# Sharing per-partition maxima across the partitions by a product with ones on TensorE, in place of POOL's exchange, in a two-layer graph kernel

## The chip, the cores and the metric

The kernel runs on one core of a Trainium2 chip. The metric is the device time of one execution in microseconds (us). The engines are named as the profile names them: PE is TensorE (PEld is its weight loads), DVE is VectorE, ACT is ScalarE, POOL is GpSimd, SP is SyncE, which here only issues DMAs.

## The reference

```python
# N = 4096 rows, D = 512 features, adj a 4096x4096 matrix of zeros and ones
h = relu(layernorm(x))
q = h @ Wq.T + bq;  k = key @ Wk.T + bk;  v = value @ Wv.T + bv
scores = (q @ k.T) / sqrt(N)
s = scores * adj;   s = where(abs(s) < 1e-5, -1e9, s)
x1 = x + (softmax(s) @ v) @ Wm.T + bm
h2 = relu(layernorm(x1))
out = x1 + adj @ (h2 @ weight) + bias
```

## The kernel before

Every large product takes its operands as pairs of 16-bit numbers, an upper and a lower part, and sums three products of the parts. Before a 32-bit operand is split, it is multiplied by a power of two that keeps it in the range of f16. That power comes from a maximum over the whole operand: DVE reduces along the rows and leaves one value for each of the 128 partitions in a column of `mx`; an exchange over the partitions gives `gmx`, the same value in all partitions; `powers_below` makes the power of two from it in four small steps on DVE.

There are four such exchanges, all `partition_all_reduce` with a maximum on POOL. Columns 0 and 1 bound the folded weight Wq.T Wk and its bias (L559), column 4 the folded weight Wv.T Wm.T (L569), columns 2 and 3 keys and values (L573), column 5 the weight of the second layer (L584, far later in the kernel).

**The first stage** works on 8 groups of 512 rows (`NG` = 8 groups of `GT` = 4 tiles). It begins with the folding of the weights (`weight_item` on PE, its copies on ACT at L895). Then, for each group k:

- SP (`group_loads`) loads 1 MB of x, 1 MB of key and 1 MB of value. The value buffer is single: the load of group k waits until ACT has scanned group k-1. It stores the queries of group k-3 (`store_queries`, 1 MB), which waits for POOL's `q_lo`. SP's queue is in order, so what stands behind a store waits with it.
- DVE (`query_step(k)`): the row terms of group k-1 (`row_terms`, L1128), the statistics of group k (`layernorm`, up to `var_made` at L1113), the lower part of h of group k-1 (`lower_h`, L1140), the scales of the normalisation (`norm_scales`, up to `rs_made` at L1122), the maximum of the keys (`scans`, L1134). The order of `lower_h` and `norm_scales` is the other one for k = 1.
- ACT, in an order written out by hand: the upper part of h of group k-1 (`upper_h`, L905), the scan of the values of group k (`bound_values`, L879), then the four blocks of the query of group k-2 (`query(k-2, o)`: L913 empties the PSUM bank 4+o with scale and bias into one of the two buffers of `q32`, L918 makes the upper part), with `root(k)` (L869) after the first block and `normalise(k)` (L874) after the second. Two query blocks stand behind each other after `normalise`.
- PE: `turn_x(k)` transposes x (L682), then `query_products(k-1)` makes four blocks of 12 matmuls into banks 4 to 7 (L670). After the last group it transposes four key tiles (L697), makes the products of the last query group, and transposes four more key tiles.
- POOL (`lower_queries(k)`): four lower parts of the query (L565). A `q32` buffer comes free for ACT only when POOL has made the lower part of what it held: `query(k, o)` waits for the `q_lo` of block o-2.

POOL works in order. The exchange of column 4 stands between `lower_queries(0)` and `lower_queries(1)`, that of columns 2 and 3 between `lower_queries(5)` and `lower_queries(6)`.

After the queries, ACT splits key tiles (L946) and the first group of values (`split_upper(0)`, L952), DVE makes the lower parts (L1223, L1228), SP turns the split values by DMA (L378), and PE makes the products of the values (L731) among the first row block of scores (L751). From there on the attention over 32 row blocks (L751, L740) and the second layer (L801, L825) follow.

Of the kernel before, what the change touches and what calls it, by code (L numbers as in the profile page):

```python
# [26 lines left out]
ALU = mybir.AluOpType  # L27
# [6 lines left out]
P = 128  # L34
# [48 lines left out]
def program(nc, x, adj, key, value, wq, bq, wk, bk, wv, bv, wm, bm, w1, b1, out):  # L83
    from contextlib import ExitStack
    ctx = ExitStack()
    with ctx:
# [116 lines left out]
        def bank(n):  # L203
# [7 lines left out]
        weight_product, weight_evacuated = sem("weight_product"), sem("weight_evacuated")  # L211
        maxima_made, maxima_shared, dve_own, scales_made = sem("maxima_made"), sem("maxima_shared"), sem("dve_own"), sem("scales_made")
        weight_hi, weight_lo, rs_made = sem("weight_hi"), sem("weight_lo"), sem("rs_made")
        w2_scanned, w2_scaled, w1_scanned, w1_scaled, w1_hi, w1_lo, dve_weights = [sem(n) for n in (
            "w2_scanned", "w2_scaled", "w1_scanned", "w1_scaled", "w1_hi", "w1_lo", "dve_weights")]

# [336 lines left out]
        def _(pool):  # L553
# [3 lines left out]
                               pattern=[[-1, P]], channel_multiplier=1).then_inc(ident_made, 1)  # L557
            pool.wait_ge(maxima_made, 1)
            pool.partition_all_reduce(gmx[:, 0:2], mx[:, 0:2], P, RMAX).then_inc(maxima_shared, 1)  # L559


            def lower_queries(k):
                for o in range(DB):
                    pool.wait_ge(q_hi, DB * k + o + 1)
                    pool.tensor_tensor(qst[k % 2][:, :, 1, o, :], q32[:, o % 2, :].rearrange("p (s n) -> p s n", s=GT),  # L565
                                       qst[k % 2][:, :, 0, o, :], ALU.subtract).then_inc(q_lo, 1)
            lower_queries(0)
            pool.wait_ge(w2_scanned, 1)
            pool.partition_all_reduce(gmx[:, 4:5], mx[:, 4:5], P, RMAX).then_inc(maxima_shared, 1)  # L569
            for k in range(1, NG):  # L570
                if k == NG - 2:
                    pool.wait_ge(maxima_made, 2)
                    pool.partition_all_reduce(gmx[:, 2:4], mx[:, 2:4], P, RMAX).then_inc(maxima_shared, 1)  # L573
                lower_queries(k)
# [8 lines left out]
            pool.wait_ge(w1_scanned, 1)  # L583
            pool.partition_all_reduce(gmx[:, 5:6], mx[:, 5:6], P, RMAX).then_inc(maxima_shared, 1)  # L584
            add_bias(NT - 1)
# [17 lines left out]
        def _(pe):  # L603
# [40 lines left out]
            for a in range(DB):  # L644
# [4 lines left out]
                weight_item(turned)  # L649
            pe.wait_ge(weight_evacuated, item[0])  # L650
            for d in range(DB):
                weight_item(product(lambda a: wv_s[:, a, d * P:(d + 1) * P], lambda a: wmT[:, a, :]))
# [3 lines left out]
            pe.wait_ge(weight_evacuated, item[0])  # L656

            def query_products(k):
                pe.wait_ge(h_hi, GT * (k + 1))
                pe.wait_ge(h_lo, GT * (k + 1))  # L660
                if k == 0:
                    pe.wait_ge(weight_hi, 1)
                    pe.wait_ge(weight_lo, 1)
                for o in range(DB):
                    if k:
                        pe.wait_ge(q32_made, DB * k + o - 3)
                    n = 0
                    for lh, rh in ((0, 0), (0, 1), (1, 0)):
                        for a in range(DB):
                            last = pe.matmul(bank(4 + o), mhl[:, a, lh, o * P:(o + 1) * P], hT[k % 2][:, rh, a, :],  # L670
                                             start=(n == 0), stop=(n == 3 * DB - 1))
                            n += 1
                    last.then_inc(q_product, 1)
# [189 lines left out]
        def _(act):  # L863
# [94 lines left out]
            act.wait_ge(scales_made, 2)  # L958
            act.wait_ge(weight_lo, 2)
            act.wait_ge(q_product, DB * (NG - 1))  # L960
# [114 lines left out]
        def _(dve):  # L1075
# [61 lines left out]
            def lower_h(g):  # L1137
                for s in range(GT):
                    dve.wait_ge(h_hi, GT * idx(g) + s + 1)
                    dve.scalar_tensor_tensor(hT[g[1]][:, 1, :, s * P:(s + 1) * P], bank(s).rearrange("p (a n) -> p a n", a=DB), 0.0,  # L1140
                                             hT[g[1]][:, 0, :, s * P:(s + 1) * P], ALU.max, ALU.subtract).then_inc(h_lo, 1)

            layernorm((0, 0), own.base + own.k)
            norm_scales((0, 0))
# [4 lines left out]
            dve.tensor_reduce(mx[:, 1:2], cs[:, 0:DB], AX_X, ALU.max, apply_absolute_value=True).then_inc(maxima_made, 1)  # L1149
            dve.wait_ge(maxima_shared, 1)  # L1150

# [29 lines left out]
            for k in range(1, NG):  # L1181
                query_step(k)
                if k == 2:
                    dve.wait_ge(weight_evacuated, 15)
                    dve.wait_ge(wvm_in, 48)
                    wch.mark(dve.tensor_tensor(b2_b[:], b2_b[:], bm_b, ALU.add))
                    dve.tensor_reduce(mx[:, 4:5], w232, AX_XY, ALU.max, apply_absolute_value=True).then_inc(w2_scanned, 1)
                if k == 4:
                    dve.wait_ge(maxima_shared, 2)
                    powers_below(wch, 4, 5, G_W2)  # L1190
                    dve.tensor_copy(fl[:, 7:8], fl[:, 4:5]).then_inc(w2_scaled, 1)
# [3 lines left out]
            dve.tensor_reduce(mx[:, 2:4], kmx[:], AX_X, ALU.max).then_inc(maxima_made, 1)  # L1195
            row_terms(group(NG - 1))
            dve.wait_ge(weight_hi, 2)
            dve.scalar_tensor_tensor(w2hl[:, :, 1, :], w232, col(G_W2), w2hl[:, :, 0, :], ALU.mult, ALU.subtract).then_inc(weight_lo, 1)
            lower_h(group(NG - 1))
            dve.wait_ge(maxima_shared, 3)  # L1200
            powers_below(own, 2, 4, G_K)
# [114 lines left out]
            def attention_step(s, c):  # L1316
# [51 lines left out]
                else:  # L1368
# [6 lines left out]
                    lower_h2(NT - 2)  # L1375
                    dve.wait_ge(maxima_shared, 4)
                    powers_below(wch, 5, 6, G_W1)
# [101 lines left out]
```

## Time and profile before

| what | value |
|---|---|
| median of 3 runs | 2147.74 us (2147.1 to 2149.09) |
| the profiled execution, its own time | 2148.0 us |
| its span, first to last instruction | 2146.2 us |
| PE busy | 2107.9 us, 98% of the span |
| DVE, ACT, POOL busy | 1338.7, 722.1, 223.7 us |
| mean granted TensorE clock | 0.994 of full speed |
| the chain that ended last | PE 91%, ACT 3%, DMA 3%, issue 2%, DVE 1%, POOL 0% |

The span lies 1.8 us inside the execution's own time. The chain is followed back from the last instruction, at each step to what released it; "issue" in it is time in which an engine waited for nothing that the profile shows.

### The profile page before, as it was taken

What the parts mean: (1) busy time and instruction counts of PE and PEld (TensorE: products, weight loads), DVE (VectorE), ACT (ScalarE), POOL (GpSimd) and SP (SyncE); (2) the same over time, 40 slices, a digit from 0 to 9 for tenths busy, and PEclk for the clock granted to TensorE, in tenths of its full rate; (3) what the DMA queues carried; (4) which work ended last, traced back from release to release, by engine and by line L of the source; (5) the groups of instructions that cost most, each with busy time, mean ns of one, the idle gap of its engine ahead of it and who ended that gap; (6) DMA issues with size and microseconds to landing.
All of it is one profiled execution on the core that took longest, in us unless ns stands there. A gap on an engine that the chain in (4) does not pass through costs nothing.

```text
span 2146.2 us, 25158 instructions
## 1 busy us (share of the span) xinstructions
PE 2107.9 (98%) x9736; PEld 971.1 (45%) x9736; DVE 1338.7 (62%) x1744; ACT 722.1 (34%) x922; POOL 223.7 (10%) x107
## 2 busy tenths in 40 slices
PE   8897999999999999999999999999999999999999
PEld 5444444444444444444444444444444444444444
DVE  3784567767766766676676667677664555555552
ACT  3784344443343344334334434433441100000000
POOL 0231000000000000000000000000000023333331
PEclk9999999999999999999999999999999999999999
DMA  5675637455455535645554554564556799999992
GB/s 201 245 249 163 177 79 191 103 133 157 122 124 135 152 103 134 171 105 132 140 139 114 132 164 103 132 160 118 125 131 242 193 269 268 261 260 266 266 267 60
DMA packets 532012, 358.72 MB, mean 167 GB/s; under 512 B 471808, under 2 KB 471808, under 8 KB 523776
## 3 DMA queue, kind: packets, MB, share of 16 engines
q1 hardware_dynamic: 531968, 358.14, 61.0%
q8 instruction: 27, 0.44, 0.1%
q14 instruction: 17, 0.14, 0.0%
HBM read 207.10 MB, written 33.55 MB: 112 GB/s over the span
## 4 chain that ended last, share of the span: by engine, by line
PE 91%; ACT 3%; DMA 3%; issue 2%; DVE 1%; POOL 0%; SPq 0%; ACTq 0%; POOLq 0%
PE ps L740 31%; PE ps L751 30%; PE ps L825 21%; PE ps L801 4%; PE ps L731 3%; DMA work_region<-in_L_gnn_value_dram 1%; PE ps L617 1%; DMA work_region<-work_region 1%; PE ps L624 1%; ACT work_region L913 1%; DVE work_region L1228 0%; ACT work_region L879 0%; ACT work_region L952 0%; ACT work_region L918 0%; POOL work_region L565 0%
## 5 line engine op out<-in xcount | busy, mean ns | idle before, releaser
L751 PE MATMUL ps<-key_region,work_region 128*128 128x512 f16 x3072 | 671.8, 380 | 0.4 <-DMA work_region<-q_scr 0.4
L740 PE MATMUL ps<-value_region,work_region 128*128 128x512 f16 x3072 | 669.8, 380 | 2.3 <-DMA work_region<-work_region 2.3
L740 PEld LDWEIGHTS ps<-value_region,work_region 128*128 128x128 f16 x3072 | 301.0, 98 | 366.1 <-issue 5.0
L751 PEld LDWEIGHTS ps<-key_region,work_region 128*128 128x128 f16 x3072 | 300.8, 98 | 363.8 <-issue 1.9
L825 PE MATMUL ps<-key_region,value_region 128*128 128x512 f16 x2048 | 442.2, 379 | 0.0
L825 PEld LDWEIGHTS ps<-key_region,value_region 128*128 128x128 bf16 x2048 | 200.4, 98 | 241.6
L1282 DVE SCALAR_TENSOR_TENSOR work_region<-ps,r_s,work_region 128x512 f32<-128x512 f32 x256 | 190.0, 750 | 191.7 <-PE ps L751 191.7
L974 ACT ACTIVATE work_region<-work_region 128x1024 f32<-128x1024 f32 x128 | 135.2, 1056 | 406.5 <-DVE work_region L1250 391.6
L1256 DVE TENSOR_TENSOR work_region<-work_region 128x1024 f16<-128x1024 f32 x128 | 156.3, 1222 | 114.0 <-ACT work_region L992 114.0
L980 ACT ACTIVATE work_region<-work_region,nbias,sc 128x1024 f32<-128x1024 f32 x128 | 158.1, 1235 | 86.8 <-DVE nbias L1276 86.8
L579 POOL TENSOR_TENSOR work_region<-work_region,b_b 128x512 f32<-128x512 f32 x32 | 44.9, 1405 | 1360.7 <-DMA work_region<-in_x_dram 1349.9
L590 POOL TENSOR_TENSOR work_region<-work_region 128x512 f32<-128x512 f32 x32 | 135.7, 4241 | 367.1 <-DMA work_region<-x_scr 367.1
L992 ACT CAST work_region<-work_region 128x1024 f16<-128x1024 f32 x128 | 133.6, 1045 | 108.1 <-DMA work_region<-work_region 103.5
L1250 DVE TENSOR_TENSOR work_region<-work_region 128x1024 f32<-128x1024 f32 x128 | 167.2, 1306 | 4.4
L1252 DVE TENSOR_REDUCE rmax<-work_region 128x1 f32<-128x1024 f32 x128 | 156.2, 1220 | 4.4
L1410 DVE SCALAR_TENSOR_TENSOR work_region<-ps,sc,work_region 128x512 f32<-128x512 f32 x32 | 24.0, 751 | 214.3 <-PE ps L825 214.3
L1402 DVE SCALAR_TENSOR_TENSOR work_region<-work_region 128x4096 bf16<-128x4096 f32 x32 | 141.6, 4425 | 4.0
L1248 DVE TENSOR_SCALAR work_region<-work_region,sc 128x1024 f32<-128x1024 f32 x128 | 121.2, 947 | 0.3 <-ACT work_region L974 0.3
L731 PE MATMUL ps<-work_region 128*128 128x512 f16 x384 | 85.8, 379 | 1.6 <-DMA work_region<-work_region 1.6
L1292 DVE SCALAR_TENSOR_TENSOR work_region<-ps,linv,work_region 128x512 f32<-128x512 f32 x32 | 24.0, 751 | 86.0 <-PE ps L740 86.0
L997 ACT ACTIVATE work_region<-work_region 128x512 f16<-128x512 f32 x32 | 20.1, 629 | 168.9 <-DVE work_region L1310 168.9
L1400 DVE CAST work_region<-work_region 128x4096 bf16<-128x4096 f32 x32 | 73.1, 2285 | 0.0
(130 smaller groups left out, 1101.5 us busy)
## 6 DMA issues: line engine op xcount, KB each, us to landing
work_region<-in_adj_dram SPq DMA_DIRECT2D x64, 2048.0 KB, 8.2
work_region<-in_L_gnn_value_dram SPq DMA_DIRECT2D x12, 1024.0 KB, 8.6
work_region<-in_x_dram SPq DMA_DIRECT2D x8, 1024.0 KB, 8.0
value_region<-in_L_gnn_key_dram SPq DMA_DIRECT2D x8, 1024.0 KB, 10.6
q_scr<-work_region SPq DMA_DIRECT2D x8, 1024.0 KB, 5.3
work_region<-q_scr SPq DMA_DIRECT2D x32, 256.0 KB, 8.0
work_region<-in_x_dram SPq DMA_DIRECT2D x32, 256.0 KB, 3.8
x_scr<-work_region SPq DMA_DIRECT2D x32, 256.0 KB, 2.3
```

The lines of the kernel that those rows point to most:

```text
L590: pool.tensor_tensor(x1_in[b], x1_in[b], b1_b, ALU.add).then_inc(x1b_made, 1)
L731: last = pe.matmul(value_bank(v), value_T[TURNED_TO[g]][:, lh, v % GT, a, :], w2hl[:, a, rh, :], start=(n == 0), stop=(n == 3 * DB - 1))
L740: last = pe.matmul(bank(6 + b), pT[m][:, lh * (SC // P) + k, :], VV[:, (SC // P) * m + k, rh, :], start=(m == 0 and k == 0 and i == 0), st ...
L751: last = pe.matmul(bank(n % 4), qT[s[1]][:, lh, a, :], KT[:, rh, a, n * D:(n + 1) * D], start=(i == 0), stop=(i == 3 * DB - 1))
L825: last = pe.matmul(bank(b % 2), aT[:, b, m, :], SUP[:, m, h, :], start=(m == 0 and h == 0), stop=(m == NT - 1 and h == 1))
L974: act.activation(sizes, T[:, n * SC:(n + 1) * SC], ACT.Abs).then_inc(abs_made, 1)
L980: act.activation(chunk, chunk, ACT.Exp, bias=nbias[:, 2:3], scale=col(I_G), accum_out=rsum[:, n:n + 1]).then_inc(exp_made, 1)
L1250: dve.tensor_tensor(wide, wide, sizes, ALU.add).then_inc(scores_masked, 1)
L1252: dve.tensor_reduce(rmax[:, m:m + 1], wide, AX_X, ALU.max).then_inc(max_chunk, 1)
L1256: dve.tensor_tensor(phl[:, m % 2, 1, :], T[:, m * SC:(m + 1) * SC], phl[:, m % 2, 0, :], ALU.subtract).then_inc(p_lo, 1)
L1282: dve.scalar_tensor_tensor(chunk, bank(n % 4), r_s[:, bass.ds(t, 1)], chunk, ALU.add, ALU.mult).then_inc(scores_scaled, 1)
L1402: dve.scalar_tensor_tensor(unequal, tt[b], 0.0, a_bf[:, b, :], ALU.add, ALU.not_equal, accum_out=miss[:, bass.ds(t, 1)]).then_inc(adj_comp ...
```

## The change

The first three exchanges leave POOL. In their place PE multiplies the 128x128 matrix `ones` (f32, all 1) by the columns of `mx`, which puts the sum of the 128 partial maxima into every partition of PSUM bank 7, and DVE copies it from there to `gmx`. The sum lies between the maximum and 128 times the maximum, so the power of two made from it is equal or smaller. The exchange of column 5 stays on POOL, with a semaphore of its own.

Bank 7 is also the bank of query block 3. So PE waits, ahead of a later product of maxima, until all blocks of the query group before have been emptied (`q32_made` up to `DB*k`), and it starts block 3 only when DVE has copied the maxima (`maxima_copied`). The product for column 4 stands at the head of `query_products(2)`, that for columns 2 and 3 at the head of `query_products(6)`. DVE makes the power of column 4 after `query_step(3)` instead of after `query_step(4)`; the copy of columns 2 and 3 stands after the row terms of the last group, ahead of the lower part of the folded value weight.

```diff
@@ semaphores
+        maxima_copied, w1_shared = sem("maxima_copied"), sem("w1_shared")
@@ POOL
-            pool.wait_ge(maxima_made, 1)
-            pool.partition_all_reduce(gmx[:, 0:2], mx[:, 0:2], P, RMAX).then_inc(maxima_shared, 1)
...
-            lower_queries(0)
-            pool.wait_ge(w2_scanned, 1)
-            pool.partition_all_reduce(gmx[:, 4:5], mx[:, 4:5], P, RMAX).then_inc(maxima_shared, 1)
-            for k in range(1, NG):
-                if k == NG - 2:
-                    pool.wait_ge(maxima_made, 2)
-                    pool.partition_all_reduce(gmx[:, 2:4], mx[:, 2:4], P, RMAX).then_inc(maxima_shared, 1)
+            for k in range(NG):
                 lower_queries(k)
@@ PE, after the transposes of Wm and their wait for weight_evacuated
+            def share_maxima(first, last):
+
+                pe.matmul(bank(7)[:, 0:last - first], ones[:], mx[:, first:last], start=True, stop=True).then_inc(maxima_shared, 1)
+            pe.wait_ge(maxima_made, 1)
+            share_maxima(0, 2)
@@ PE, query_products(k)
+            SHARED_AT = {2: (2, (4, 5)), NG - 2: (3, (2, 4))}
...
+                if k in SHARED_AT:
+                    pe.wait_ge(maxima_made, SHARED_AT[k][0])
+                    pe.wait_ge(q32_made, DB * k)
+                    share_maxima(*SHARED_AT[k][1])
                 for o in range(DB):
                     if k:
                         pe.wait_ge(q32_made, DB * k + o - 3)
+                    if o == DB - 1 and k in (0, *SHARED_AT):
+                        pe.wait_ge(maxima_copied, SHARED_AT[k][0] if k else 1)
@@ ACT, ahead of the first key tiles
             act.wait_ge(scales_made, 2)
-            act.wait_ge(weight_lo, 2)
@@ DVE
+            def copy_maxima(first, last, n):
+                dve.wait_ge(maxima_shared, n)
+                dve.tensor_copy(gmx[:, first:last], bank(7)[:, 0:last - first]).then_inc(maxima_copied, 1)
+                dve.wait_ge(maxima_copied, n)
+
...
-            dve.wait_ge(maxima_shared, 1)
+            copy_maxima(0, 2, 1)
...
-                if k == 4:
-                    dve.wait_ge(maxima_shared, 2)
+                if k == 3:
+                    copy_maxima(4, 5, 2)
                     powers_below(wch, 4, 5, G_W2)
...
             row_terms(group(NG - 1))
+            copy_maxima(2, 4, 3)
             dve.wait_ge(weight_hi, 2)
...
-            dve.wait_ge(maxima_shared, 3)
             powers_below(own, 2, 4, G_K)
```

## Rows read from the trace of the kernel before

**Rows 1.** The page's head: the span, and each engine's busy time.
```profile
span 2146.2 us, 25158 instructions
PE 2107.9 (98%) x9736; PEld 971.1 (45%) x9736; DVE 1338.7 (62%) x1744; ACT 722.1 (34%) x922; POOL 223.7 (10%) x107
```

**Rows 2.** The chain by time (start us, us, what), 0 to 330 us.
```profile
76.92 5.88 issue
82.81 0.38 POOL gmx L569
83.25 9.82 issue
...
100.96 12.23 DMA work_region<-in_L_gnn_value_dram
```

**Rows 3.** ACT's timeline around column 4's exchange (start, us, line, [idle before <-releaser]).
```profile
84.38 2.93 ACT L874 ACTIVATE work_region<-work_region,mean_rs,rs 128x512 f32<-128x512 f32 x4 [1.35 <-DVE mean_rs L1122]
94.34 0.78 ACT L913 ACTIVATE work_region<-ps,cq,sc 128x512 f32<-128x512 f32 x1 [7.03 <-POOL work_region L565]
...
97.00 2.05 ACT L905 ACTIVATE work_region<-ps 128x512 f16<-128x512 f32 x4
...
113.21 1.91 ACT L879 ACTIVATE work_region<-work_region 128x2048 f32<-128x2048 f32 x1 [1.94 <-DMA work_region<-in_L_gnn_value_dram]
```

**Rows 4.** ACT's timeline around the exchange of columns 2 and 3.
```profile
150.09 0.77 ACT L913 ACTIVATE work_region<-ps,cq,sc 128x512 f32<-128x512 f32 x1
...
170.59 0.78 ACT L913 ACTIVATE work_region<-ps,cq,sc 128x512 f32<-128x512 f32 x1 [14.36 <-POOL work_region L565]
...
181.00 2.42 ACT L946 ACTIVATE key_region<-ps,sc 128x512 f16<-128x512 f32 x4
183.29 2.02 ACT L952 ACTIVATE work_region<-work_region,sc 128x2048 f16<-128x2048 f32 x1
```

**Rows 5.** PE's timeline, the same columns.
```profile
34.13 17.43 PE L617 MATMUL ps<-key_region 128*128 128x512 f32 x40 [0.67 <-ACT key_region L895]
...
85.33 2.68 PE L682 MATMUL ps<-ident,work_region 128*128 128x128 f32 x16 [1.69 <-ACT work_region L874]
...
149.41 10.52 PE L670 MATMUL ps<-key_region,work_region 128*128 128x512 f16 x48
159.77 1.91 PE L697 MATMUL ps<-ident,value_region 128*128 128x128 f32 x16
```

**Rows 6.** Line 635, f32 matmuls of one column: duration ns min/median/max, first and last start.
```profile
L635 PEld LDWEIGHTS ps<-bcol,key_region x32: 190/192/337, 23.4 to 28.2; 128*128 128x128 f32 x32
L635 PE MATMUL ps<-bcol,key_region x32: 167/250/353, 23.8 to 28.2; 128*128 128x1 f32 x32
```

**Rows 7.** Timelines of DVE and ACT around the first exchange.
```profile
33.41 0.21 DVE L1152 TENSOR_SCALAR sc<-gmx 128x1 f32<-128x1 f32 x1 [0.55 <-POOL gmx L559]
...
51.60 0.58 ACT L895 COPY b_b<-ps 128x512 f32<-128x512 f32 x1 [1.25 <-PE ps L617]
```

**Rows 8.** DVE's timeline around the other two exchanges.
```profile
81.38 2.48 DVE L1140 SCALAR_TENSOR_TENSOR key_region<-ps,key_region 128x512 f16<-128x512 f32 x4
...
84.26 2.28 DVE L1134 TENSOR_REDUCE kmx<-value_region 128x1 f32<-128x2048 f32 x1
87.34 0.69 DVE L1128 SCALAR_TENSOR_TENSOR work_region<-work_region 128x512 bf16<-128x512 f32 x1 [0.80 <-ACT work_region L874]
...
92.71 0.17 DVE L1113 TENSOR_SCALAR mv<-mv 128x4 f32<-128x4 f32 x1
...
148.13 0.17 DVE L1195 TENSOR_REDUCE mx<-kmx 128x2 f32<-128x16 f32 x1
...
152.31 3.23 DVE L1198 SCALAR_TENSOR_TENSOR work_region<-key_region,sc,work_region 128x2048 f16<-128x2048 f32 x1
```

**Rows 9.** Busy time by stretch: PE, PEld, DVE, ACT, POOL, granted clock, DMA share, GB/s.
```profile
95.00:104.00 9.00, 5.35 (x24) 2.27 (x24) 3.93 (x8) 8.87 (x17) 3.96 (x5) 1.00 0.52 146
162.00:172.00 10.00, 5.45 (x25) 2.30 (x24) 0.00 (x0) 1.38 (x3) 2.26 (x2) 0.87 0.34 147
```

More of the change, by code:

```diff
@@ L212, in program @@
         maxima_made, maxima_shared, dve_own, scales_made = sem("maxima_made"), sem("maxima_shared"), sem("dve_own"), sem("scales_made")
+        maxima_copied, w1_shared = sem("maxima_copied"), sem("w1_shared")
         weight_hi, weight_lo, rs_made = sem("weight_hi"), sem("weight_lo"), sem("rs_made")
-        w2_scanned, w2_scaled, w1_scanned, w1_scaled, w1_hi, w1_lo, dve_weights = [sem(n) for n in (
-            "w2_scanned", "w2_scaled", "w1_scanned", "w1_scaled", "w1_hi", "w1_lo", "dve_weights")]
+        w2_scaled, w1_scanned, w1_scaled, w1_hi, w1_lo, dve_weights = [sem(n) for n in (
+            "w2_scaled", "w1_scanned", "w1_scaled", "w1_hi", "w1_lo", "dve_weights")]
         x_loaded = [sem(f"x_loaded{b}") for b in range(2)]
@@ L583, in _ @@
             pool.wait_ge(w1_scanned, 1)
-            pool.partition_all_reduce(gmx[:, 5:6], mx[:, 5:6], P, RMAX).then_inc(maxima_shared, 1)
+            pool.partition_all_reduce(gmx[:, 5:6], mx[:, 5:6], P, RMAX).then_inc(w1_shared, 1)
             add_bias(NT - 1)
@@ L1186, in _ @@
                     wch.mark(dve.tensor_tensor(b2_b[:], b2_b[:], bm_b, ALU.add))
-                    dve.tensor_reduce(mx[:, 4:5], w232, AX_XY, ALU.max, apply_absolute_value=True).then_inc(w2_scanned, 1)
-                if k == 4:
-                    dve.wait_ge(maxima_shared, 2)
+                    dve.tensor_reduce(mx[:, 4:5], w232, AX_XY, ALU.max, apply_absolute_value=True).then_inc(maxima_made, 1)
+                if k == 3:
+                    copy_maxima(4, 5, 2)
                     powers_below(wch, 4, 5, G_W2)
@@ L1375, in attention_step @@
                     lower_h2(NT - 2)
-                    dve.wait_ge(maxima_shared, 4)
+                    dve.wait_ge(w1_shared, 1)
                     powers_below(wch, 5, 6, G_W1)
```

## The prediction, made before the changed kernel was run

> **What bounds the kernel now.** I read the page's head first. PE is busy for 98% of the span [rows 1], so over most of the kernel nothing but PE's own work can move the end. The change touches only the first 190 us, and there the question is another one: when does PE's closed run of products begin? What comes after about 225 us is a run of fixed length, so each microsecond by which the first stage ends earlier should come off the whole.
>
> The second view was the chain in order of time over the first 330 us. It passes through POOL twice, and both times POOL does almost nothing there. Ahead of the exchange of column 4 stand 5.88 us of "issue", the exchange itself takes 0.38, and 9.82 us of "issue" follow before POOL's next ordinary instruction; the exchange of columns 2 and 3 repeats the pattern, the second of two, with gaps of 5.76 and 9.50 us [rows 2]. So an exchange that stands between ordinary POOL work costs about 16 us, of which its own 0.4 is the least. The first exchange (L559) shows nothing of this, since POOL idles there from its last work of the setup until the queries come.
>
> The third view was ACT's timeline, since ACT is what POOL releases. In round 3 ACT ends `normalise` at 87.3 and stands 7.03 us for POOL's lower part before the third query block; at the end of the stage it stands 14.36 us [rows 3, 4]. These 21.4 us are the most that the change can give. The rest of the working asks what is late next once POOL no longer is.
>
> **The change part by part.** All sums are made against the profiled execution, 2148.0 us (span 2146.2 and 1.8 around it). It lies 0.3 us above the median of the runs, which is nothing here.
>
> *First product (columns 0 and 1).* Its maxima are ready at about 32.9, while PE comes to this place at 34.13, after the wait for ACT's copies [rows 5]. The trace has no single matmul with an f32 weight load and two columns. The nearest rows are L635's: 0.19 + 0.17 = 0.36 us at least, 0.34 + 0.35 = 0.69 at most [rows 6]. I take 0.5 until the result can be read and 0.2 for DVE's copy, as DVE's other small operations take (0.21 for L1152 [rows 7]), with 0.1 for the two handovers: DVE goes on at 34.9 instead of 33.41, 1.5 late. That delay goes through the scale, `mhl` and the second normalisation to ACT's copies of the last weight items. There ACT waits 1.25 us for PE at 51.60 [rows 7], with two copies of 0.5 ahead of it, so all but some 0.2 is covered; PE's own chain is late by the product it now holds, 0.36 to 0.69. Together +0.4 us, bounds +0.15 and +0.9 (the latter if the cover were not there in full). All later times of the stage move by it, so it is booked once.
>
> *Exchange of column 4: what goes.* Without it POOL has its lower parts ready 1.2 us after ACT's upper parts, as in all other rounds. ACT's two query blocks after `normalise` then start at 87.3 instead of 94.34. From there to `upper_h(3)` they take 97.00 - 94.34 = 2.66 us, so `upper_h(3)` comes at 89.9 instead of 97.00: 7.1 us earlier [rows 3].
>
> *What comes in its place.* PE has x turned at 88.0 (85.33 + 2.68 [rows 5]). Before it could go on at once; now it waits until block 3 of group 1 has been emptied. By ACT's new times that is 87.3 + 1.3 + 0.8 = 89.4, then 0.5 for the product: the four blocks start at 89.9, 1.9 us late, and end at 100.4. ACT wants the first at about 94 and the last at about 101, so this lies beside ACT's work, by less than 1 us for the last block. The wait that costs is DVE's. DVE stands in `copy_maxima` from 86.6 (84.26 + 2.28, end of the key scan [rows 8]) until 89.9, copies, makes the powers in five small operations of 0.2 us, and begins the row terms of group 3 at 91.1 instead of 87.34: 3.8 us late. Queued behind them are the statistics of group 4 (`var_made`, 92.9 before, now 96.7), `lower_h(3)` (2.48 us) and the scales of the normalisation (three operations, 0.6 us), so `rs_made` comes at 99.7 [rows 8]. ACT, without the delay, would be at `normalise(4)` at 89.9 + 2.05 + 2.0 + 2 x 1.4 = 96.8. It stands 2.9 us, ends `normalise(4)` at 102.6, the two query blocks at 105.3 and `upper_h(4)` at 107.3.
>
> *What gives part of it back.* In round 5 ACT already waits 1.94 us for the load of the values [rows 3], so the loads decide next. SP can issue x and key of round 5 when the row terms of group 3 are made (87.34 + 2.5 + 3.8 = 93.7) and value at about 95, after the scan of round 4 (93.9) and two issues, against 100.96 before. With the 12.23 us that this load took from issue to landing [rows 2] it lands at 107.3. So the scan of round 5 starts at 107.3 instead of 113.21, whether by ACT or by the load: 5.9 us earlier. In round 6 the query store is issued only some 4 us earlier and so lies closer to the value load; up to 1 us may be lost there. I book 5.5 us. The bounds are 7.0 (the whole of ACT's wait) and 3.5 (DVE's delay is not made good: 7.1 - 2.9, less 0.7 for loads that collide).
>
> *Moving the powers of column 4 from round 4 to round 3* is in the sum above. The wait of ACT for `weight_lo` costs nothing either way: DVE makes it before the `scales_made` for which ACT waits in the same place.
>
> *Exchange of columns 2 and 3.* I write the times as they were before, all shifted equally by the first gain. POOL's gap goes, and ACT would reach the first key tiles some 10 us earlier. But during that gap PE was ahead, and now PE is the one that is late. The maxima are ready at 148.3 [rows 8]. Group 5's last block is emptied at 150.09 + 0.77 = 150.9 [rows 4]; with 0.5 for the product, `query_products(6)` begins at 151.4 instead of 149.41. It takes 10.5 us, to 161.9; four key tiles take 1.8, to 163.7; the last query group takes another 10.5, to 174.2 [rows 5]. ACT follows the last block: two operations, 1.4 us, to 175.7. DVE isn't in the way: its copy waits for 151.9 but DVE is in the row terms until 152.3, and then 3.2 for L1198, 2.5 for `lower_h(7)` and 2 for the scales put it at about 160.3, ahead of PE and ACT. So the key tiles 4 to 7 begin on ACT at 175.7 instead of 181.00, and `split_upper(0)` at 178.0 instead of 183.29 [rows 4]: 5.3 us. From there DVE's lower part, the turning by DMA and the products of the values follow one another in latency and move along. Bounds: 4 (the key tiles and ACT's last blocks fit less well, 0.7 for a longer product and 0.6 for PE's restart), and 6.5 (if the modelled 1.9 + 10.5 us of PE hide another microsecond of slack).
>
> *The sum*: 5.5 + 5.3 - 0.4 = 10.4 us, so 2148.0 - 10.4 = 2137.6; I say 2137.5.
>
> *A rule weighed against the rows.* The trace shows 5.8 to 5.9 us ahead of an exchange and 9.5 to 9.8 behind it [rows 2]. The Trainium skill (GPSIMD Engine Reference, Instruction dispatch) says that the first call of freshly loaded POOL code pays about 6 us that no instruction shows. By that alone, an estimate from its figure, an exchange costs 6.4 us, the first gain would be 6.3 before losses and the second still PE's 5.3, so the sum would be about 9.5; the trace agrees on the front gap and shows more behind, and the trace decides.
>
> **The rivals.**
>
> *Both gains in full.* If PE isn't the next in line at the end (the key tiles and the last group overlap what I take in a row), ACT's 10 us come through, and if DVE's delay is swallowed the first gain is 7.0: 2148.0 - 10.1 - 7.0 + 0.4 = 2131.3. Against it: two query groups of 10.5 us can't overlap on one engine. Chance 0.07.
>
> *The loads take the first gain.* Value, x, key and the query store come closer together. If the value load then takes 15 to 16 us instead of 12.23, ACT waits 3.5 more and the first gain is 2: 2148.0 - 2 - 5.3 + 0.4 = 2141.1. For it: ACT waits for this load already. Against it: the 12.23 us [rows 2] were taken with x and key issued right ahead of the value load, and so will the new ones be. Chance 0.14.
>
> *The gaps aren't the exchange's.* If POOL's 16 us came from something else in its queue, they stay, and each of three places pays 0.4 us for a product and copy that are slower than 0.38: 2149.2. Against it: over 32 lower parts (L565) only the two behind an exchange start after "issue" of this size. The Trainium skill (GPSIMD Engine Reference, Engine selection) gives a reduction along the partitions to POOL, which for the bare operation the rows bear out: 0.38 us [rows 2] against 0.36 to 0.69 [rows 6] and a copy. Chance 0.04.
>
> *Slower: PE's clock falls at the new waits.* Ahead of both later products PE now stands 1.4 to 2 us. If the granted clock fell to the lower of its two levels (1.2 instead of 2.4 GHz) at both, each of the two query groups behind would take 21 instead of 10.5 us: 2148.0 - 10.4 + 21 = 2158.6. It decides once more than 10.4 us of PE time on the path runs doubled, that is one whole group. For it: after PE's stand of 4.6 us near 167 the clock was 0.87 [rows 9]. Against it: after the stand of 2 us before 95.17 it was 1.00 over 95 to 104 [rows 9]. Chance 0.03.
>
> **How the numbers follow.** The forecast has 0.72; its own range, from the bounds of its terms, is 2148.0 - 7.0 - 6.5 + 0.15 = 2134.7 to 2148.0 - 3.5 - 4 + 0.9 = 2141.4. To hold 8 in 10 it must take in part of the cases beside it: 2133 to 2142. A measurement of this kernel can tell about 0.2% (4.3 us) from no change, so faster begins below 2143.4: 0.72 + 0.07 + 0.14 = 0.93 faster, 0.04 the same, 0.03 slower.
>
> **What the changed kernel's profile would show.** POOL's two gaps gone, and the lower parts 0.2 to 5 us behind one another throughout. A DVE stand of about 3.3 us before the copy of column 4, and ACT's wait for `rs_made` of nearly 3 us in round 4. The scan of round 5 at about 107.7 instead of 113.2. PE in one run of products from `query_products(6)` to the key tiles 4 to 7, with no wait over 1 us, and `split_upper(0)` near 173 (183.3 - 5.5 - 5.3 + 0.4). From 330 us on the same lengths as before. The prediction is wrong if ACT's `split_upper(0)` comes before 169 or after 177, if ACT waits for values by more than 3 us in a round after the fifth, or if the granted clock of PE lies under 0.9 between the two later products.

## The result, and the profile after

The changed kernel takes 2132.22 us, the median of 4 runs (2131.45 to 2132.96), beside 2147.42 for the kernel before (4 runs, 2144.08 to 2149.09). The ratio is 0.9931 with a 95% interval of 0.9914 to 0.9948, so it is faster by 0.5 to 0.9%. That is the forecast way, but more of it: 15.2 us between the medians where 10.4 were forecast, and 0.8 us below the lower end of the range.

The profiled execution takes 2132.96 us by its own time, against 2148.0 for the profiled one of before: 15.04 less. The page's head, the counterpart of [rows 1]:

```profile
span 2131.1 us, 25162 instructions
PE 2104.8 (99%) x9742; PEld 971.4 (46%) x9742; DVE 1336.2 (63%) x1747; ACT 723.0 (34%) x922; POOL 225.5 (11%) x104
```

POOL's timeline (start, us, line; in brackets the idle time before and what ended it) around the place where the exchange of column 4 stood. The 5.88 and 9.82 us of [rows 2] are gone; each lower part comes when ACT has made its upper part:

```profile
75.62 1.39 POOL L563 TENSOR_TENSOR work_region<-work_region 128x512 f16<-128x512 f32 x1 [0.17 <-ACT work_region L924]
80.79 1.16 POOL L563 TENSOR_TENSOR work_region<-work_region 128x512 f16<-128x512 f32 x1 [3.78 <-ACT work_region L924]
83.61 1.15 POOL L563 TENSOR_TENSOR work_region<-work_region 128x512 f16<-128x512 f32 x1 [1.66 <-ACT work_region L924]
89.34 1.16 POOL L563 TENSOR_TENSOR work_region<-work_region 128x512 f16<-128x512 f32 x1 [4.58 <-ACT work_region L924]
```

ACT's timeline, the counterpart of [rows 3, 4]. The stand of 7.03 us is no longer there (87.85 follows 85.01 at once; the 1.49 us ahead of 85.01 were 1.35 before). In round 4 ACT now stands 1.19 and 1.49 us for DVE, and 0.81 for PE. At 113.21 it used to wait for values; now the scan begins at 108.39 with no wait. The first split of values begins at 171.59 instead of 183.29:

```profile
85.01 2.93 ACT L880 ACTIVATE work_region<-work_region,mean_rs,rs 128x512 f32<-128x512 f32 x4 [1.49 <-DVE mean_rs L1127]
87.85 0.76 ACT L919 ACTIVATE work_region<-ps,cq,sc 128x512 f32<-128x512 f32 x1
...
90.50 2.05 ACT L911 ACTIVATE work_region<-ps 128x512 f16<-128x512 f32 x4
...
95.25 0.78 ACT L919 ACTIVATE work_region<-ps,cq,sc 128x512 f32<-128x512 f32 x1 [0.81 <-PE ps L676]
...
97.97 0.20 ACT L875 ACTIVATE rs<-mv 128x4 f32<-128x4 f32 x1 [1.19 <-DVE mv L1118]
...
100.99 2.93 ACT L880 ACTIVATE work_region<-work_region,mean_rs,rs 128x512 f32<-128x512 f32 x4 [1.49 <-DVE mean_rs L1127]
...
108.39 1.93 ACT L885 ACTIVATE work_region<-work_region 128x2048 f32<-128x2048 f32 x1
...
135.20 1.91 ACT L885 ACTIVATE work_region<-work_region 128x2048 f32<-128x2048 f32 x1
...
167.96 0.78 ACT L919 ACTIVATE work_region<-ps,cq,sc 128x512 f32<-128x512 f32 x1 [1.16 <-PE ps L676]
...
171.59 2.02 ACT L958 ACTIVATE work_region<-work_region,sc 128x2048 f16<-128x2048 f32 x1
```

PE's timeline, the counterpart of [rows 5]. L646 is the new product. From 145.30 on PE runs without a stand through both last query groups and eight key tiles, and ACT follows it (it stands 1.16 us before most blocks, as at 167.96 above):

```profile
34.16 0.38 PE L646 MATMUL ps<-mx,ones 128*128 128x2 f32 x2 [0.68 <-ACT key_region L901]
...
90.08 0.56 PE L646 MATMUL ps<-mx,ones 128*128 128x1 f32 x2 [0.97 <-ACT work_region L919]
90.50 12.48 PE L676 MATMUL ps<-key_region,work_region 128*128 128x512 f16 x48
...
145.08 0.35 PE L646 MATMUL ps<-mx,ones 128*128 128x2 f32 x2 [1.43 <-ACT work_region L919]
145.30 10.52 PE L676 MATMUL ps<-key_region,work_region 128*128 128x512 f16 x48
155.65 1.91 PE L703 MATMUL ps<-ident,value_region 128*128 128x128 f32 x16
157.40 10.52 PE L676 MATMUL ps<-work_region 128*128 128x512 f16 x48
```

DVE's copy of column 4, the row that answers to [rows 8]. It waited 3.50 us:

```profile
90.68 0.16 DVE L1150 COPY gmx<-ps 128x1 f32<-128x1 f32 x1 [3.50 <-PE ps L646]
```

### The profile page after: what moved, and what is told of

The parts are those of the page before. It is cut to its first block, busy times and chain, and to the rows that moved or that the text cites. A ratio compares the mean times of both kernels' runs of the same rounds, so it can differ in the third digit from the quotient of the medians.

```text
span 2131.1 us, 25162 instructions
## 1 busy us (share of the span) xinstructions
PE 2104.8 (99%) x9742; PEld 971.4 (46%) x9742; DVE 1336.2 (63%) x1747; ACT 723.0 (34%) x922; POOL 225.5 (11%) x104
## 4 chain that ended last, share of the span: by engine, by line
PE 93%; DMA 2%; DVE 2%; ACT 2%; issue 1%; POOL 0%; SPq 0%; ACTq 0%
PE ps L746 31%; PE ps L757 30%; PE ps L831 21%; PE ps L807 4%; PE ps L737 3%; DMA work_region<-in_L_gnn_value_dram 1%; PE ps L676 1%; PE ps L609 1%; PE ps L616 1%; DMA work_region<-work_region 1%; PE ps L703 0%; ACT work_region L958 0%; DVE work_region L1238 0%; ACT work_region L880 0%; ACT work_region L919 0%
```

## Where the microseconds are: one table over all profiles

For each profile the times of four events were read from the timelines: POOL's first lower part (where the rounds with queries begin), the value scan of round 7, the first split of values, and the first product of probabilities with values in the attention. Then come two stretches, from that product to the second layer's first product, and from the start of the last matmul to the end of the span. The last column is the median of the timed runs in us; (1) marks a single execution.

| kernel | first lower part | scan 7 | first split | attention product | to second layer | last matmul to end | median |
|---|---|---|---|---|---|---|---|
| before | 68.2 | 141.1 | 183.3 | 329.8 | 1286.3 | 5.4 | 2147.4 |
| before_again | 68.2 | 140.8 | 183.6 | 329.8 | 1284.6 | 5.4 | 2146.3 (1) |
| first_only | 67.9 | 139.1 | 181.6 | 327.4 | 1284.6 | 5.9 | 2145.8 |
| two_exchanges | 65.6 | 138.3 | 181.2 | 326.8 | 1286.3 | 5.5 | 2146.4 |
| col4_only | 68.5 | 135.1 | 177.6 | 323.5 | 1286.3 | 5.9 | 2140.8 |
| cols23_only | 67.6 | 139.6 | 176.0 | 320.6 | 1284.6 | 6.2 | 2139.0 |
| changed | 68.6 | 135.2 | 171.6 | 317.3 | 1284.6 | 4.5 | 2132.2 |
| after_again | 67.7 | 133.9 | 170.4 | 316.0 | 1284.6 | 4.5 | 2132.4 |
| idle_exchange | 71.6 | 145.7 | 183.8 | 329.4 | 1286.3 | 4.5 | 2140.0 |
| copy_behind_rows | 68.4 | 133.9 | 170.3 | 314.8 | 1286.3 | 4.4 | 2132.1 |
| share_in_block1 | 68.7 | 135.6 | 170.3 | 316.1 | 1286.3 | 4.5 | 2130.3 |
| both_moves | 65.8 | 131.0 | 165.8 | 311.6 | 1284.6 | 4.5 | 2129.1 |

The first column already differs by up to 6 us between kernels whose code ahead of it is nearly the same. So single profiles are compared by stretches, not by their ends. A profile is also of one execution: that of idle_exchange took 2146.8 us, 6.8 above its median, that of share_in_block1 3.2 above, that of both_moves 1.8 below. From the first lower part to scan 7 the profiles with column 4's exchange on POOL as before (before, before_again, first_only, two_exchanges, cols23_only) take 71.2 to 72.9 us, those of col4_only and the changed kernel 66.2 to 66.6. From scan 7 to the first split, those with the exchange of columns 2 and 3 on POOL take 42.2 to 42.9, cols23_only and the changed kernel 36.4 to 36.5. The idle exchange's 38.1 is treated with its run.

Timed again beside the experiments, the kernel before had medians of 2146.57 (22 runs), 2147.29 (19) and 2146.68 us (9).

## The experiments

### The changed kernel again, and its parts one by one

> The changed kernel once more, for its spread and its clock. The gain at the first split of the values (183.3 to 171.6 us) should be 11.7 us again. Theory A: the 3.4 us beyond it in the first profile (0.8 between there and 330 us, 1.7 where the clock of the kernel before fell for 3.4 us at the first product of the attention, 0.9 after the last matmul) are in part chance, so the ratio's gain scatters between 12 and 16 us. Theory B: they belong to the change, and the time is 2132 within 1 us in each run.

Measured: 2132.44 us (5 runs, 2131.62 to 2134.37), ratio 0.9939 (0.9925 to 0.9952). The two medians lie 0.2 us apart, while single executions spread over 2.8 us; one, at 2134.37, lies outside theory B's "within 1 us in each run". The gain is 14.1 us between the medians and 13.1 by the ratio (10.3 to 16.1). The stretch from the first lower part to the first split is 102.7 us, after 103.0 in the first profile and 115.1 in that of before. The gains by ratio, 14.8 and 13.1 us, lie where theory A put them.

> The kernel before, with only the exchange of columns 0 and 1 replaced by the product with ones. Theory A: PE's chain is 0.3 us later, nothing else: the time of before, +0.3. Theory B (the later gain of 3.4 us hangs on PE's and the loads' phase, which any shift moves): up to 2 us either way.

The edit, against the kernel before (its copy on DVE left out here):

```diff
-            pool.wait_ge(maxima_made, 1)
-            pool.partition_all_reduce(gmx[:, 0:2], mx[:, 0:2], P, RMAX).then_inc(maxima_shared, 1)
...
+            pe.wait_ge(maxima_made, 1)
+            pe.matmul(bank(7)[:, 0:2], ones[:], mx[:, 0:2], start=True, stop=True).then_inc(first_shared, 1)
```

Measured: 2145.82 us (11 runs), ratio 0.9996 (0.9987 to 1.0005). No difference that can be told, and room for neither more than 2.8 us of gain nor 1.1 of loss. The 0.3 us of PE's chain is seen when the two first profiles are compared (the first transposes of x begin at 52.50 in the changed kernel, at 52.24 before), not in the time.

> Only the exchange of column 4 replaced, the other two stay on POOL. Theory A: the parts add up, the scan of round 7 comes 6.2 us earlier, POOL's stand at the end of the stage remains at 14 us, and the time is 6 to 7 us under before. Theory B: what is won in round 3 is lost again in POOL's stand at the end, and the gain is under 3 us.

The edit, against the changed kernel. It also puts the exchange of columns 0 and 1 back on POOL; DVE makes the power of column 4 in round 3, as in the changed kernel.

```diff
+            SHARED_AT = {2: (2, (4, 5))}
...
+                if k == NG - 2:
+                    pool.wait_ge(maxima_made, 3)
+                    pool.partition_all_reduce(gmx[:, 2:4], mx[:, 2:4], P, RMAX).then_inc(w1_shared, 1)
```

Measured: 2140.81 us (11 runs), ratio 0.9974 (0.9965 to 0.9983), a gain of 5.6 us (3.6 to 7.5). ACT's timeline shows the stand at the end of the stage unchanged in size, only earlier:

```profile
164.92 0.78 ACT L923 ACTIVATE work_region<-ps,cq,sc 128x512 f32<-128x512 f32 x1 [14.74 <-POOL work_region L566]
```

So what round 3 wins isn't lost at the end: theory A, though the time's gain lies just under its 6 to 7 us. From the first lower part to scan 7 the profile is 6.3 us shorter than that of before.

> Only the exchange of columns 2 and 3 replaced, the other two stay on POOL. Theory A: ACT's stand of 14.4 us turns into stands for PE, and the first split of the values comes 5.8 us earlier, so the time is 5.8 us under before, or 7 to 9 if the 3.4 us beyond the stage come with this part. Theory B: the full stand less PE's start, 10 us.

The edit, against the changed kernel. It also puts the exchange of columns 0 and 1 back on POOL and the power of column 4 back behind query step 4.

```diff
+            SHARED_AT = {NG - 2: (3, (2, 4))}
...
+            lower_queries(0)
+            pool.wait_ge(maxima_made, 2)
+            pool.partition_all_reduce(gmx[:, 4:5], mx[:, 4:5], P, RMAX).then_inc(w1_shared, 1)
```

Measured: 2138.98 us (6 runs), ratio 0.9969 (0.9956 to 0.9981), a gain of 6.7 us (4.1 to 9.4). From scan 7 to the first split it takes 36.4 us instead of 42.2: theory A. ACT's 14.36 us of [rows 4] have become stands for PE:

```profile
93.66 0.78 ACT L923 ACTIVATE work_region<-ps,cq,sc 128x512 f32<-128x512 f32 x1 [7.00 <-POOL work_region L566]
112.55 1.91 ACT L889 ACTIVATE work_region<-work_region 128x2048 f32<-128x2048 f32 x1 [1.93 <-DMA work_region<-in_L_gnn_value_dram]
139.61 1.91 ACT L889 ACTIVATE work_region<-work_region 128x2048 f32<-128x2048 f32 x1 [0.59 <-DMA work_region<-in_L_gnn_value_dram]
152.50 0.78 ACT L923 ACTIVATE work_region<-ps,cq,sc 128x512 f32<-128x512 f32 x1 [0.54 <-PE ps L680]
155.09 0.78 ACT L923 ACTIVATE work_region<-ps,cq,sc 128x512 f32<-128x512 f32 x1 [1.16 <-PE ps L680]
```

The three parts add up by their ratios to 0.9 + 5.6 + 6.7 = 13.2 us, the whole gave 13.1 and, in its first measurement, 14.8 (1 - 0.9931 of 2147.4).

### What the gaps on POOL belong to

> The kernel before, with the exchange of column 4 made twice in a row (the extra one into a column that nobody reads). Theory A (the gaps are paid for going to the exchange's code and back): one gap of 6 ahead of the two, one of 9.5 to 10 behind, 0.4 to 1 us between, time of before plus 0.5 to 1. Theory B (each exchange has its own gaps): 16 us more on POOL, of which some 14 reach the time.

The edit, against the kernel before:

```diff
+            pool.partition_all_reduce(spare[:], mx[:, 4:5], P, RMAX).then_inc(spare_shared, 1)
             pool.partition_all_reduce(gmx[:, 4:5], mx[:, 4:5], P, RMAX).then_inc(maxima_shared, 1)
```

Measured: 2146.38 us (11 runs), ratio 0.9997 (0.9988 to 1.0006). POOL's timeline:

```profile
80.73 0.38 POOL L571 PARTITION_ALL_REDUCE spare<-mx  x1 [6.63 <-issue]
81.02 0.42 POOL L572 PARTITION_ALL_REDUCE gmx<-mx  x1
90.89 2.26 POOL L567 TENSOR_TENSOR work_region<-work_region 128x512 f16<-128x512 f32 x2 [9.45 <-issue]
```

One gap ahead, one behind, 0.29 us between: the gaps are paid once for the pair and not once for each exchange, as theory A has it. What POOL does in them, the trace doesn't show; that it changes over to the exchange's code and back fits, and isn't shown. The time allows for up to 1.3 us of loss (interval of the ratio), so the 0.5 to 1 us that theory A added is neither shown nor ruled out; the 14 us of theory B are.

> The changed kernel, plus one exchange on POOL between the lower parts of query groups 0 and 1, into a column that nobody reads. Theory A (the gaps around an exchange belong to POOL's change of code, whoever waits for its result): 6 and 9.5 us of idle POOL are back, ACT stands 7 us for POOL in round 3, the first split of the values comes 5 to 6 us later, and the time is 5 to 6 us over the changed kernel's. Theory B (the cost was DVE and POOL waiting for one another): no gap, and under 1 us.

The edit, against the changed kernel, in part:

```diff
+            lower_queries(0)
+            pool.wait_ge(maxima_made, 2)
+            pool.partition_all_reduce(spare[:], mx[:, 4:5], P, RMAX).then_inc(w1_shared, 1)
+            for k in range(1, NG):
```

Measured: 2140.02 us (9 runs, to 2146.8), ratio to before 0.9968 (0.9958 to 0.9978); the changed kernel in its two measurements had 2132.2 and 2132.4. So an exchange whose result nobody reads costs 7.7 us between the medians (6.2 and 7.9 by the middle values of the ratios). On POOL's timeline, and then ACT's:

```profile
86.15 0.38 POOL L568 PARTITION_ALL_REDUCE spare<-mx  x1 [6.13 <-issue]
96.64 2.26 POOL L564 TENSOR_TENSOR work_region<-work_region 128x512 f16<-128x512 f32 x2 [10.11 <-issue]
```

```profile
97.90 0.78 ACT L923 ACTIVATE work_region<-ps,cq,sc 128x512 f32<-128x512 f32 x1 [7.26 <-POOL work_region L564]
```

That is theory A, dearer than its 5 to 6 us: from the first lower part to scan 7 this kernel takes 74.1 us, 7.5 more than the changed one, so nothing of ACT's 7.26 was made good behind it. The rival that the gaps aren't the exchange's is out.

The profile has another loss, behind scan 7. PE stood 1.43 us ahead of the product for columns 2 and 3, as in the changed kernel, but here the granted clock then fell (0.86 over 155.5 to 168 us, where the changed kernel has 1.00 over 145 to 156), and the four blocks took 12.19 us instead of 10.52:

```profile
155.81 12.19 PE L680 MATMUL ps<-key_region,work_region 128*128 128x512 f16 x48
```

From scan 7 to the first split this profile takes 38.1 us, 1.7 more than the changed kernel.

### What was late next

> The changed kernel, with DVE's copy of column 4 and its powers moved from the end of query step 3 to behind the row terms of query step 4. Theory A (DVE's 3.5 us of wait make ACT's 2.7 us in round 4, and ACT sets the round): the copy waits under 0.5 us, round 4 gets 2.3 us shorter, and 1 to 2.3 us reach the time. Theory B (the loads decide rounds 5 to 7): round 4 gets shorter, but ACT then stands for values, and under 0.7 us reach the time.

The edit, against the changed kernel (the same lines leave their place behind query step 3):

```diff
             def query_step(k):
                 row_terms(group(k - 1))
+                if k == 4:
+                    copy_maxima(4, 5, 2)
+                    powers_below(wch, 4, 5, G_W2)
...
```

Measured: 2132.11 us (5 runs), ratio 0.9934 (0.9920 to 0.9947), the changed kernel's time. DVE's copy no longer waits (it starts at 91.22, right behind the row terms), and ACT's stands for DVE in round 4 are gone. But ACT now stands twice for PE there, whose four blocks take 12.37 us (in the changed kernel 12.48, and one stand of 0.81), and in rounds 5 and 7 it stands for the value load:

```profile
94.98 0.78 ACT L919 ACTIVATE work_region<-ps,cq,sc 128x512 f32<-128x512 f32 x1 [0.71 <-PE ps L676]
97.57 0.78 ACT L919 ACTIVATE work_region<-ps,cq,sc 128x512 f32<-128x512 f32 x1 [0.96 <-PE ps L676]
...
107.21 1.91 ACT L885 ACTIVATE work_region<-work_region 128x2048 f32<-128x2048 f32 x1 [0.78 <-DMA work_region<-in_L_gnn_value_dram]
...
133.91 1.91 ACT L885 ACTIVATE work_region<-work_region 128x2048 f32<-128x2048 f32 x1 [0.24 <-DMA work_region<-in_L_gnn_value_dram]
```

From the first lower part to scan 7 it takes 65.5 us, 0.7 to 1.1 less than the changed kernel. Of the 2.7 us of stands for DVE that went, PE took back 0.9 and the loads 1.0. So theory A's 1 us or more isn't seen in the time, but the loads are only half of the reason, and theory B's wording isn't shown either. The interval of the ratio is 5.8 us wide: the time alone can't tell the two theories apart.

> The changed kernel, with the product for columns 2 and 3 moved from the head of query products 6 to between their blocks 0 and 1. At the head PE stood 1.4 us for ACT and took 0.2 to 0.4 for the product; one block later (2.6 us) the bank has long been emptied. Theory A (PE sets the end of the stage): the first split of the values comes 1.4 to 1.6 us earlier and so does the time, 2130.8. Theory B (ACT or the loads set it): under 0.5 us.

The edit, against the changed kernel:

```diff
-                if k in SHARED_AT:
-                    pe.wait_ge(maxima_made, SHARED_AT[k][0])
-                    pe.wait_ge(q32_made, DB * k)
-                    share_maxima(*SHARED_AT[k][1])
                 for o in range(DB):
+                    if k in SHARED_AT and o == (0 if k == 2 else 1):
+                        pe.wait_ge(maxima_made, SHARED_AT[k][0])
+                        pe.wait_ge(q32_made, DB * k)
+                        share_maxima(*SHARED_AT[k][1])
```

Measured: 2130.25 us (5 runs, 2127.83 to 2133.46), ratio 0.9922 (0.9909 to 0.9936). From scan 7 to the first split it takes 34.7 us, 1.7 less than the changed kernel: theory A, PE sets the end of the stage. The medians agree with it (2.0 us), but the intervals of the two ratios overlap, so the time alone wouldn't prove it.

> Both moves: column 4 copied behind the row terms, and the product for columns 2 and 3 one block later. The first alone shortened round 4 but left the time as it was, ACT then stood 0.8 us for the values of round 5. Theory A: again only the second counts, 1.5 us under the changed kernel. Theory B: with PE out of the way at the end the first counts too, 2.5 us.

Both edits together. Measured: 2129.12 us (5 runs, 2127.32 to 2131.95), ratio 0.9923 (0.9909 to 0.9936), 3.1 to 3.3 us under the changed kernel's medians and the lowest median of all. PE's timeline: the product stands between two blocks with no wait, and the blocks follow the transposes directly:

```profile
137.40 2.17 PE L688 MATMUL ps<-ident,work_region 128*128 128x128 f32 x16
139.41 2.75 PE L676 MATMUL ps<-key_region,work_region 128*128 128x512 f16 x12
142.00 0.28 PE L646 MATMUL ps<-mx,ones 128*128 128x2 f32 x2
142.14 7.93 PE L676 MATMUL ps<-key_region,work_region 128*128 128x512 f16 x36
```

The stretch from the first lower part to the first split is 100.1 us, 2.6 to 2.9 under the changed kernel. Between A (1.5) and B (2.5) the profile speaks for B; the ratios don't part the two. By stretches each move gives here what it gave alone: 65.2 us to scan 7 (copy_behind_rows 65.5) and 34.8 from there to the first split (share_in_block1 34.7). In this execution, though, the granted clock stayed at 1.00 from 87 to 95 us, and ACT had no stand for PE in round 4.

### Chance in a profile

> The kernel before, for one more profile. Theory A (the first profile of before was a slow one: in the profile with only the first product changed the stage was 1.7 us shorter and the clock did not fall at the attention's first product): here too the first split of the values comes at 181 to 183 us, and the stretch from the first product of the attention to the second layer takes 1284.6 or 1286.3 us by whether the clock falls there. Theory B: before always has 183.3 and 1286.3.

Measured: 2146.25 us. The two profiles of before differ most in one place. PE stands 2.3 us for the first turned probabilities, and in the first profile the granted clock then fell; in this one it didn't. The two starts, first profile and second:

```profile
329.82 10.48 PE L740 MATMUL ps<-value_region,work_region 128*128 128x512 f16 x40 [2.26 <-DMA work_region<-work_region]
```

```profile
329.80 10.52 PE L740 MATMUL ps<-value_region,work_region 128*128 128x512 f16 x48 [2.24 <-DMA work_region<-work_region]
```
The busy time in the stretch from 326 to 340 us (PE, PEld, DVE, ACT, POOL, granted clock, DMA share, GB/s), in the same order:

```profile
326.00:340.00 14.00, 11.74 (x48) 4.85 (x46) 13.69 (x17) 4.63 (x5) 1.27 (x1) 0.88 0.80 161
```

```profile
326.00:340.00 14.00, 11.76 (x56) 5.12 (x53) 13.69 (x17) 4.55 (x5) 1.27 (x1) 1.00 0.79 160
```

In the second PE did 56 matmuls in the time in which it did 48 in the first. Eight matmuls of 0.216 us are the 1.7 us by which the table's stretch to the second layer differs. Of the twelve profiles six have 1284.6 and six 1286.3, with and without the change. The rest of theory A wasn't borne out: the first split came at 183.6, not at 181 to 183. The other place of chance is the start of the stage: idle_exchange's first lower part comes at 71.6, with a granted clock of 0.77 over 24 to 54 us, where before has 0.89 (68.2) and both_moves 0.94 (65.8).

## Why the prediction was wrong, step by step

**Right: the mechanism.** The two gaps were the exchange's, ACT was what they held up, ACT's 21.4 us came through only in part, DVE's stand was next in round 4 and PE next at the end.

**The first product**: +0.4 forecast, +0.26 to +0.32 in this pair of profiles, no difference in the time of first_only.

**The first gain**: 5.5 forecast. In this pair of profiles it is 6.2 (72.9 to 66.6), over all profiles some 5.8. DVE's wait was 3.50 where 3.3 was forecast, ACT's stands 1.19 + 1.49 = 2.7 where 2.9 was. The scan of round 5 came at 108.39, without a wait for its load; the forecast said about 107.7. As far as the rows show, those 0.7 us come from one small operation of DVE, L1118, which ACT waits for in round 4: it took 0.87 us, where its counterpart in [rows 8] took 0.17. It ran beside a lower part on POOL and ended 0.02 us after it:

```profile
97.07 0.87 DVE L1118 TENSOR_SCALAR mv<-mv 128x4 f32<-128x4 f32 x1
```

```profile
96.76 1.16 POOL L563 TENSOR_TENSOR work_region<-work_region 128x512 f16<-128x512 f32 x1 [4.94 <-ACT work_region L924]
```

The term that was mis-sized comes after it: up to 1 us was to be lost to loads behind round 5, and 0.4 of the 5.9 us was booked for it. The opposite happened. In the kernel before, ACT stood 1.44 us for the values of round 7:

```profile
141.12 1.91 ACT L879 ACTIVATE work_region<-work_region 128x2048 f32<-128x2048 f32 x1 [1.44 <-DMA work_region<-in_L_gnn_value_dram]
```

Now that scan starts at 135.20 with no stand, and the two rounds from scan 5 to scan 7 take 26.8 us instead of 27.9: 1.1 us came back there.

**The second gain**: 5.3 forecast, 5.8 seen in this pair (42.2 to 36.4), 6.2 over all. Here the term was PE's run. I took 0.5 + 10.5 + 1.8 + 10.5 = 23.3 us; from the start of the product to the start of the last key tiles it was 167.76 - 145.08 = 22.7. The durations of rows are modelled to the end of the last matmul, and the next starts 0.16 us earlier.

**The step that failed is the tail of the sum.** I wrote that what comes behind the first stage is a run of fixed length, booked nothing for it, and made the sum against one profile. In this pair of profiles the tail gave 3.4 us. The difference of the two profiles, 15.04 us, is -0.3 (start) + 6.2 + 5.8 (the two gains) + 0.8 (first split to the attention) + 1.7 (clock at its first product) + 0.9 (last matmul to the end), 15.1 by these rounded terms. Of the 3.4 us in the last three, 1.7 is shown to be chance in the profile of before: later runs of that kernel have medians 0.5 to 1.2 us under the 2147.74 shown ahead of the prediction, and profiles with and without the change show either length. The 0.8 is hardly more than the scatter (the stretch from the first split to the attention takes 144.5 to 146.5 over the profiles). The 0.9 stays open: the six profiles in which all three exchanges are products (that with the idle exchange among them) have 4.4 to 4.5 us, the other six 5.4 to 6.2. What differs is the time behind DVE's last operation, in which the last store lands: 4.20 us of it in before, whose span is 2146.2, and 3.32 in the changed kernel, whose span is 2131.1. Whether that hangs on the change isn't shown.

```profile
2141.25 0.75 DVE L1410 SCALAR_TENSOR_TENSOR work_region<-ps,sc,work_region 128x512 f32<-128x512 f32 x1 [13.00 <-PE ps L825]
```

```profile
2127.03 0.75 DVE L1420 SCALAR_TENSOR_TENSOR work_region<-ps,sc,work_region 128x512 f32<-128x512 f32 x1 [13.00 <-PE ps L831]
```

So of the 4.8 us between 10.4 and 15.2, the two gains account for 1.2 and chance in the base for 0.5 (by the later medians) to 1.7 (by the clock in its profile); the rest, with the 0.8 and the 0.9 in it, is not explained by any run. A range with a width for the scatter of single executions (up to 3 us each way here, as the table's first column shows) would have held the result, which lies only 0.8 us outside; mine had the bounds of its terms in it and some room for the rivals.

**The rivals.** "Both gains in full" would give 2131.3, near the measured time, but not by its mechanism: ACT's 14.36 us did turn into waits for PE. "The loads take the first gain" did not happen. "PE's clock falls at the new waits" did happen, in the one place where it hardly counts. Busy time from 87 to 95 us of the changed kernel:

```profile
87.00:95.00 8.00, 6.98 (x25) 3.24 (x24) 4.32 (x17) 7.38 (x12) 2.31 (x2) 0.57 0.62 231
```

The four blocks behind the product for column 4 took 12.48 us instead of 10.52, and ACT stood 0.81 us for the first of them. The sign I had named for it, a clock under 0.9 between the two later products, was there at their start. Behind the second product the stand was 1.43 us and the clock stayed full here, but in the profile of idle_exchange it fell behind the same stand and cost 1.7 us. So the rival's wait is real, and what it costs is far less than the 21 us that were put to it. In col4_only the clock stayed at 1.00 behind column 4's product, and its stretch to scan 7 is the changed kernel's: 66.6 us both. That is why the fall there is said to hardly count.

**The rule on POOL's code** that was weighed (the Trainium skill, GPSIMD Engine Reference, Instruction dispatch: about 6 us at the first call of freshly loaded code) agrees in size with the gap ahead of every exchange that stands between lower parts, 5.8 to 6.6 us. That code is loaded in that gap, no run here shows. The gap behind it, 9.5 to 10.2 us, is the larger part and was read from the trace.

## What to carry to other kernels

An operation of 0.4 us can cost 16 us of its engine: look at the idle time on both sides of it, and at who waits for the ordinary work queued behind it, before judging it by its duration; and put such operations side by side, or where the engine has nothing else to do. When it moves to the bottleneck engine, place it where its bank is already free and its consumer isn't yet waiting: one block later for the product and one step further back for its copy gave a median 3 us lower here (2.6 to 2.9 us by the stretches of the profiles; the intervals of the ratios overlap). A gain summed from one profile inherits that profile's chance, so the range needs the scatter of single executions beside the bounds of the terms.

## What the runs showed of the hardware that was not expected

Two exchanges in a row start 0.29 us apart, so the 6 and 9.5 us around them are paid per change of POOL's work and not per exchange. A small operation on DVE that starts beside a lower part on POOL can last until that ends: L1118 took 0.87 us instead of 0.17. Other small ones ran beside POOL without it, such as the copy at 90.68 (0.16 us), and what parts the two isn't shown. And steps of 1.7 us come and go with the granted clock: after the same stand of 2.3 us it fell in one execution of the kernel before and stayed full in the next.
